# Seven landing buffers for the adjacency tiles, degrees from the diagonal of the banks, and a store by groups

### What does this kernel compute?

```python
def _L0_gnn_ref(feat, A, W):
    A_hat = A + jnp.eye(N, dtype=A.dtype)
    d = jnp.sum(A_hat, axis=1)
    dinv = 1.0 / jnp.sqrt(d)
    A_norm = dinv[:, None] * A_hat * dinv[None, :]
    feat_agg = A_norm @ feat
    agg = jax.nn.relu(feat_agg @ W)
    norm = jnp.linalg.norm(agg, axis=1, keepdims=True)
    return agg / jnp.maximum(norm, EPS)
# its feed-forward layer: 30 steps of h + 0.01 tanh(h), silu, layer norm, h @ W.T + b
# the other layers reuse A (row sums, inverse roots) and end in the last expert layer's x
```

### Which lines change?

Seven landing buffers take the place of four: the five buffers of the work area, the tile `xn`, and a part of `rows_flat`, both unused at that time. The transfer of x goes first in the queue and the five small transfers go between adjacency tiles 4 and 5; VectorE's three small operations on them move behind the ninth tile. TensorE does 32 matmuls of ones before the first tile. The degrees are no longer copied as a row and turned: for each group VectorE multiplies the bank by the identity, reduces along each tile and adds 1, and GpSimd takes the inverse roots group by group. VectorE scales the features before it finishes the first layer's small weights, and TensorE's fill is 12 matmuls, not 8. The result is stored in one transfer per group and one for the partial tile, each group's after its last addition.

```diff
--- before.py
+++ after.py
@@ -37,6 +37,7 @@
 SLOTS = (E1 * NT + BLOCKS) * P
 ROW = P + 2
 RING = 7
+LOADS = 7
 EARLY = len(GROUPS[0]) + len(GROUPS[1])
 FULL = -(-(TOP_K * P * EARLY - E1 * (P - 1)) // P)
 
@@ -213,14 +214,12 @@
 
         s_small = sem("small_loaded")
         s_x = sem("x_loaded")
-        s_adj = [sem(f"adj_loaded{i}") for i in range(4)]
+        s_adj = [sem(f"adj_loaded{i}") for i in range(LOADS)]
         s_adj_hi = sem("adj_hi_ready")
         s_adj_lo = sem("adj_lo_ready")
         s_adj_out = sem("adj_lo_stored")
         s_consts = sem("constants_ready")
         s_deg_row = sem("degree_rows_summed")
-        s_deg_sb = sem("degree_row_copied")
-        s_deg_col = sem("degree_columns_done")
         s_deg = sem("degrees_ready")
         s_dinv = sem("inverse_roots_ready")
         s_f0_m = sem("f0_scaled_weight")
@@ -327,12 +326,12 @@
         s_bnr = sem("bn_roots")
         s_exp = [{k: sem(f"l{n}_{k}") for k in ("w1_loaded", "even_loaded", "odd_loaded", "w1_hi", "w1_lo", "product1", "hidden1", "product2", "hidden2",
                                                 "product3", "column", "accumulated")} for n in (2, 3)]
-        s_final = sem("result_ready")
         s_out = sem("out_stored")
         s_dve = sem("vector_order")
         s_act = sem("scalar_order")
         s_pool = sem("gpsimd_order")
 
+        LOAD = [*R, xn[:], *(rows_flat[:, TP * n:TP * (n + 1)] for n in range(LOADS - len(R) - 1))]
         lo_flat = adj_lo[:].rearrange("p k c -> p (k c)")
         KS = [adj_lo[:, HEADS + v, :] for v in range(KV_HEADS)]
         QH, QL, KHL = (adj_lo[:, HEADS + KV_HEADS + 1 + n, :] for n in range(3))
@@ -462,15 +461,16 @@
 
         @block.sync
         def _(sp):
-            for t, src in ((ident, "ident"), (f0_wt, "f0_wt"), (f0_lnw, "f0_lnw"), (f0_lnb, "f0_lnb"), (f0_b, "f0_b")):
-                sp.dma_start(t[:], d[src]).then_inc(s_small, 16)
             sp.dma_start(x[:].rearrange("p (t c) -> p t c", c=P),
                          d["x"].rearrange("(t p) c -> p t c", p=P)).then_inc(s_x, 16)
 
             for k in range(NT):
-                if k >= 4:
-                    sp.wait_ge(s_adj_lo, k - 3)
-                sp.dma_start(R[k % 4][:], d["adj_t"][k * P:(k + 1) * P, :]).then_inc(s_adj[k % 4], 16)
+                if k == LOADS - 2:
+                    for t, src in ((ident, "ident"), (f0_wt, "f0_wt"), (f0_lnw, "f0_lnw"), (f0_lnb, "f0_lnb"), (f0_b, "f0_b")):
+                        sp.dma_start(t[:], d[src]).then_inc(s_small, 16)
+                if k >= LOADS:
+                    sp.wait_ge(s_adj_lo, k - LOADS + 1)
+                sp.dma_start(LOAD[k % LOADS][:], d["adj_t"][k * P:(k + 1) * P, :]).then_inc(s_adj[k % LOADS], 16)
             for t, src in ((gnn_w, "gnn_w"), (l1_bias, "l1_bias"), (l2_scale, "l2_scale")):
                 sp.dma_start(t[:], d[src]).then_inc(s_small, 16)
             for t, src in SMALL2:
@@ -578,23 +578,22 @@
 
 
             pe.wait_ge(s_consts, 2)
+            for _ in range(32):
+                mm(PS[7][:, 0:P], ones_r[:], ones_r[:], start=True, stop=True)
             for k in range(NT):
                 pe.wait_ge(s_adj_hi, k + 1)
                 pe.wait_ge(s_adj_lo, k + 1)
                 for g in range(NG):
                     mm(PS[g][:, 0:WIDTH[g]], ones_r[:], adj_hi[:, k, COLS[g]], start=(k == 0), stop=False)
                     last = mm(PS[g][:, 0:WIDTH[g]], ones_r[:], adj_lo[:, k, COLS[g]], start=False, stop=(k == NT - 1))
-            last.then_inc(s_deg_row, 1)
+                    if k == NT - 1:
+                        last.then_inc(s_deg_row, 1)
 
             pe.wait_ge(s_f0_m, 2)
             mm(PS[7][:, 0:P], mean_w[:], f0_m[:], start=True, stop=True)
             mm(PS[7][:, P:2 * P], f0_lnb_b[:], f0_wt[:], start=True, stop=True).then_inc(s_f0_mm, 1)
-
-            pe.wait_ge(s_deg_sb, 1)
-            for t in range(NT):
-                last = mm(PS[6][:, t:t + 1], R[4][0:1, t * P:(t + 1) * P], ones[0:1, 0:1], start=True, stop=True)
-            last.then_inc(s_deg_col, 1)
-            fill(3, 8)
+            fill(3, 12)
+            pe.wait_ge(s_deg, NG)
 
             def aggregate_after_reload():
 
@@ -1087,13 +1086,8 @@
                 act.wait_ge(s_act, order[0])
 
             for k in range(NT):
-                act.wait_ge(s_adj[k % 4], 16 * (k // 4 + 1))
-                nc.scalar.activation(adj_hi[:, k, :], R[k % 4][:], ACT.Copy).then_inc(s_adj_hi, 1)
-            act.wait_ge(s_deg_row, 1)
-            for g in range(NG):
-                ins = nc.scalar.activation(R[4][0:1, COLS[g]], PS[g][0:1, 0:WIDTH[g]], ACT.Copy)
-            ins.then_inc(s_deg_sb, 1)
-
+                act.wait_ge(s_adj[k % LOADS], 16 * (k // LOADS + 1))
+                nc.scalar.activation(adj_hi[:, k, :], LOAD[k % LOADS][:], ACT.Copy).then_inc(s_adj_hi, 1)
             def hi_part(n):
                 for g in range(NG):
                     act.wait_ge(s_feat, NG * n + g + 1)
@@ -1437,9 +1431,9 @@
                 c = slice(GROUPS[g][0], GROUPS[g][-1] + 1)
                 pool.wait_ge(s_var, g + 1)
                 link(nc.gpsimd.tensor_tensor(rs[:, c], mv[:, c, 1], power[:, c], ALU.pow))
-            pool.wait_ge(s_deg, 1)
             for g in range(NG):
                 c = slice(GROUPS[g][0], GROUPS[g][-1] + 1)
+                pool.wait_ge(s_deg, g + 1)
                 nc.gpsimd.tensor_tensor(dinv[:, c], deg1[:, c], power[:, c], ALU.pow).then_inc(s_dinv, 1)
                 pool.wait_ge(s_dinv, g + 1)
                 nc.gpsimd.tensor_tensor(rss[:, c], rs[:, c], dinv[:, c], ALU.mult).then_inc(s_rstd, 1)
@@ -1537,7 +1531,7 @@
 
             def adj_tile(k):
                 dve.wait_ge(s_adj_hi, k + 1)
-                nc.vector.tensor_tensor(adj_lo[:, k, :], R[k % 4][:], adj_hi[:, k, :].bitcast(F32), ALU.subtract).then_inc(s_adj_lo, 1)
+                nc.vector.tensor_tensor(adj_lo[:, k, :], LOAD[k % LOADS][:], adj_hi[:, k, :].bitcast(F32), ALU.subtract).then_inc(s_adj_lo, 1)
 
             def norm_stats(src, update=None, after=None):
 
@@ -2078,26 +2072,35 @@
 
             dve.wait_ge(s_consts, 1)
             nc.vector.tensor_copy(ones_r[:], ones[:]).then_inc(s_consts, 1)
-            dve.wait_ge(s_small, 5 * 16)
-            link(nc.vector.tensor_copy(ident_r[:], ident[:]))
-            nc.vector.tensor_scalar(f0_m[:], f0_wt[:], f0_lnw[:, 0:1], None, ALU.mult).then_inc(s_f0_m, 1)
-            nc.vector.tensor_scalar(f0_lnb_b[:], f0_lnb_b[:], f0_lnb[:, 0:1], None, ALU.mult).then_inc(s_f0_m, 1)
             dve.wait_ge(s_x, 16)
             norm_stats(x)
             for k in range(NT):
+                if k == NT - 2:
+                    dve.wait_ge(s_small, 5 * 16)
+                    link(nc.vector.tensor_copy(ident_r[:], ident[:]))
+                    nc.vector.tensor_scalar(f0_m[:], f0_wt[:], f0_lnw[:, 0:1], None, ALU.mult).then_inc(s_f0_m, 1)
+                    nc.vector.tensor_scalar(f0_lnb_b[:], f0_lnb_b[:], f0_lnb[:, 0:1], None, ALU.mult).then_inc(s_f0_m, 1)
                 adj_tile(k)
+
+            for g in range(NG):
+                n = len(GROUPS[g])
+                c = slice(GROUPS[g][0], GROUPS[g][-1] + 1)
+                own = R[4][:, COLS[g]].rearrange("p (t c) -> p t c", c=P)
+                dve.wait_ge(s_deg_row, g + 1)
+                link(nc.vector.tensor_tensor(own, PS[g][:, 0:WIDTH[g]].rearrange("p (t c) -> p t c", c=P),
+                                             ident[:].unsqueeze(1).to_broadcast([P, n, P]), ALU.mult))
+                link(nc.vector.tensor_reduce(deg[:, c], own, AX.X, ALU.add))
+                nc.vector.tensor_scalar(deg1[:, c], deg[:, c], 1.0, None, ALU.add).then_inc(s_deg, 1)
+
+            features(0, 0)
 
             dve.wait_ge(s_f0_mm, 1)
             link(nc.vector.tensor_tensor(f0_m[:], f0_m[:], PS[7][:, 0:P], ALU.subtract))
             link(nc.vector.tensor_tensor(f0_b[:], f0_b[:], PS[7][:, P:2 * P], ALU.add))
             nc.vector.tensor_scalar(f0_m[:], f0_m[:], GAIN, None, ALU.mult)
             nc.vector.tensor_scalar(f0_b[:], f0_b[:], GAIN, None, ALU.mult).then_inc(s_f0_w, 1)
-            dve.wait_ge(s_deg_col, 1)
-            nc.vector.tensor_copy(deg[:], PS[6][:, 0:NT])
-            nc.vector.tensor_scalar(deg1[:], PS[6][:, 0:NT], 1.0, None, ALU.add).then_inc(s_deg, 1)
-            dve.wait_ge(s_deg, 1)
+            dve.wait_ge(s_deg, NG)
             nc.vector.reciprocal(rdeg[:], deg1[:])
-            features(0, 0)
 
             dve.wait_ge(s_dinv, NG)
             for g in range(NG):
@@ -2156,16 +2159,17 @@
                     ins = nc.vector.scalar_tensor_tensor(tile(R[2], t), tile(PS[3 + g], t % 4), rdeg[:, t:t + 1], l1_bias[:], ALU.mult, ALU.add)
                 ins.then_inc(s_pre, 1)
             later_layers()
-            nc.vector.engine_nop().then_inc(s_final, 1)
 
         @block.sync
         def _(sp):
-            sp.wait_ge(s_final, 1)
             full = NT - 1
```

(9 more changed lines are left out.)

### What does the profiler show before the change?

The page is one execution under the profiler, slowest core; times in us unless marked ns, Lnnn a source line. Parts: engine busy times, 40 slices in busy tenths (PEclk is TensorE's granted clock), DMA queues, the critical chain, the costliest instruction groups (busy, mean ns, idle before and its releaser), DMA issues.

```text
span 807.7 us, 12717 instructions
## 1 busy us (share of the span) xinstructions
PE 644.4 (80%) x3503; PEld 495.6 (61%) x3503; DVE 508.4 (63%) x2012; ACT 390.2 (48%) x869; POOL 311.7 (39%) x363
## 2 busy tenths in 40 slices
PE   3696577777777769777979987889949889898996
PEld 2585455555555558655635443779938667776775
DVE  6523999999999991685747765545541645624454
ACT  4403577777777731425377554534411346203564
POOL 2032899999999960360000313154430100100000
PEclk9889799999999989978899998799979999996999
DMA  7871910000000000001111131511253000000011
GB/s 268 281 344 58 365 46 0 0 0 0 0 0 0 0 2 0 13 0 34 37 35 54 37 95 49 214 54 57 55 228 162 4 14 26 17 1 6 20 30 41
DMA packets 25684, 53.49 MB, mean 66 GB/s; under 512 B 5018, under 2 KB 21996, under 8 KB 25004
## 3 DMA queue, kind: packets, MB, share of 16 engines
q1 hardware_dynamic: 24012, 49.62, 17.9%
q0 software_dynamic: 1632, 3.37, 1.2%
HBM read 40.99 MB, written 19.96 MB: 75 GB/s over the span
## 4 chain that ended last, share of the span: by engine, by line
PE 48%; POOL 17%; DVE 13%; issue 11%; ACT 4%; DMA 4%; SPq 1%; POOLq 0%; DVEq 0%; ACTq 0%
POOL rss L1465 12%; POOL work L1460 4%; PE bank L1042 4%; PE bank L1048 4%; PE bank L662 4%; PE bank L777 3%; PE bank L658 3%; DMA work<-in_adj_t 3%; PE bank L659 3%; PE bank L571 2%; PE bank L874 2%; PE bank L949 2%; PE bank L909 2%; PE bank L716 2%; DVE mxc L1896 2%
## 5 line engine op out<-in xcount | busy, mean ns | idle before, releaser
L693 PE MATMUL bank<-ident,work 128*128 128x128 f32 x330 | 63.4, 297 | 67.9 <-ACT work L1130 65.4
L1460 POOL TENSOR_TENSOR work<-work 128x384 f32<-128x384 f32 x120 | 112.3, 936 | 6.1 <-ACT work L1126 4.6
L687 PE MATMUL bank<-f_m,work 128*128 128x128 f32 x660 | 103.1, 291 | 0.0
L1465 POOL TENSOR_TENSOR rss<-mv,power 128x3 f32<-128x3 f32 x120 | 99.4, 828 | 1.4 <-DVE mv L2137 1.4
L2125 DVE SCALAR_TENSOR_TENSOR work<-bank,rss,f_b 128x128 f32<-128x128 f32 x330 | 94.4, 339 | 6.0 <-POOL rss L1465 5.0
L687 PEld LDWEIGHTS bank<-f_m,work 128*128 128x128 f32 x660 | 84.0, 193 | 11.6 <-ACT work L1134 7.9
L1126 ACT ACTIVATE work<-work 128x384 f32<-128x384 f32 x120 | 59.5, 496 | 65.2 <-DVE work L2125 58.6
L693 PEld LDWEIGHTS bank<-ident,work 128*128 128x128 f32 x330 | 34.7, 143 | 90.7 <-ACT work L1130 78.3
L1358 ACT ACTIVATE work<-bank,pcol 128x512 f32<-128x512 f32 (+1 forms) x84 | 60.9, 741 | 32.6 <-PE bank L718 26.4
L2132 DVE BATCH_NORM_STATS2 stats<-work 128x6 f32<-128x128 f32 x330 | 74.4, 278 | 0.0
L1666 DVE SCALAR_TENSOR_TENSOR x<-bank,wcol,x 128x128 f32<-128x128 f32 x154 | 43.5, 344 | 35.7 <-PE bank L1048 35.6
(11 more groups left out here) (334 smaller groups left out, 1422.2 us busy)
## 6 DMA issues: line engine op xcount, KB each, us to landing
work<-in_adj_t SPq DMA_DIRECT2D x11, 704.0 KB, 6.4
adj_lo_store<-adj_lo SPq DMA_DIRECT2D x1, 7744.0 KB, 22.4
slots_store<-in_slots SPq DMA_DIRECT2D x1, 7735.0 KB, 27.5
adj_lo<-adj_lo_store SPq DMA_DIRECT2D x2, 2816.0 KB, 16.4
w_both<-in_moe_w SPq DMA_DIRECT2D x16, 171.0 KB, 2.5
work<-in_moe_w SPq DMA_DIRECT2D x16, 171.0 KB, 2.4
adj_lo<-adj_lo_store SPq DMA_DIRECT2D x3, 704.0 KB, 9.3
work<-slots_store SPq DMA_DIRECT2D x29, 65.0 KB, 1.8
```

What stands on the lines that cost most here:

```text
L687: last = mm(tile(PS[NF + g], n), tile(R[2], t), f0_m[:], start=True, stop=True)
L693: last = nc.tensor.transpose(tile(PS[g], n), tile(R[0], t), ident[:])
L1460: nc.gpsimd.tensor_tensor(R[0][:, c], R[0][:, c], R[1][:, c], ALU.add).then_inc(s_h1, 1)
L1465: nc.gpsimd.tensor_tensor(rss[:, c], mv[:, c, 1], power[:, c], ALU.pow).then_inc(s_hr, 1)
```

### How fast was the old version?

| what | value |
|---|---|
| median of 3 runs | 806.45 us (801.82 to 808.02) |
| the profiled execution | 809.57 us, span 807.7 us |
| TensorE busy | 644.4 us (80%) |
| VectorE busy | 508.4 us (63%) |
| ScalarE busy | 390.2 us (48%) |
| GpSimd busy | 311.7 us (39%) |
| mean granted TensorE clock | 0.922 |

### Faster or slower?

The edit saved 0.97% of the run time.

| | before | after |
|---|---|---|
| median | 806.45 us (13 runs) | 796.64 us (13 runs) |
| lowest to highest | 798.71 to 812.24 us | 792.22 to 801.78 us |
| ratio, with its 95% interval | | 0.9903 (0.9875 to 0.9931) |
| the profiled execution, and its span | 809.57, 807.7 us | 794.84, 793.0 us |

The kernel became faster by 1.0% as the ratio of the runs has it, and by 9.8 us as the medians have it; the ratio lies on the border between "faster by over 1%" and "within 1%".

A forecast was written before the change was run, and what follows sets the result against it. The prediction took the first 47 us (waits for adjacency tiles, then the degree path) and the last 5 us as what the change shortens: 806.5 - 12 - 1.5 = 793 us, 8 times in 10 between 788 and 799.5.

The forecast's parts named there:

- faster by over 1%: Outcome class for the whole kernel's time against the kernel before; the prediction gave it a chance of 0.85.
- within 1%: Outcome class for the whole kernel's time against the kernel before; the prediction gave it a chance of 0.11.
- Loading: First stretch, waiting for adjacency tiles: VectorE's low parts end near 28 us against 36.2, about 8 us gained.
- The sum: Loading estimate: x statistics end near 8.3 us, then eleven tiles at 1.70 us plus 0.9 us of moved small operations.
- the 35 us of the forecast: Predicted start of the first product, against 47.02 us before: 12 us, 8 from loading and 4 from the degrees.
- Seven buffers: Adjacency loading: with four buffers the chain twice falls back to a transfer, for 6.36 and 7.29 us; seven avoid this.
- TensorE keeps up behind VectorE: Degree matmuls during loading: added matmuls bring TensorE to about 1.3 us a tile, ending about 1.5 us behind VectorE.
- Degrees: Degree path before the first product: copies and 22 small matmuls (3.98 us) give way to VectorE passes; 4 us gained.
- Store: End of the kernel: with only the last group outstanding, 1.5 us comes off the 5.2 us from store to end.
- All of it reaches the end: Behind the first product TensorE works without a break, so the whole 12 us of earlier start shortens the kernel.
- The rival, a TensorE at 1.2 GHz through all of the loading: Loading: eleven tiles at 2.48 us end at 37 us, later stages meet a lower clock: 817 us; chance of slower 0.04.
- the 13.5 us: Whole predicted gain: 12 us from the earlier first product and 1.5 us from the store, taking 806.5 to 793 us.

### Why was the prediction right, and where it was too large?

The forecast was 793 us, between 788 and 799.5; the kernel took 796.64 us where it had taken 806.45. The main cause of the measured gain, as the traces show it, is that the first product with the adjacency matrix starts 9.1 us earlier, at 37.94 us instead of 47.02, and that the end follows the last addition 1.7 us sooner. Of the 9.1 us, 5.35 come from the loading and 3.7 from the degrees.

- **Loading, right in mechanism, mis-sized: 8 us forecast, 5.35 measured.** The forecast had VectorE finish the low parts near 28 us; it finished at 30.85. The step that failed is the price of the five small transfers. The sum charged their 0.9 us on VectorE and nothing for their way through the queue. They hold 193 KB, which at the 420 GB/s of the tiles beside them would be 0.5 us; the tile behind them came 4.57 us after the one ahead, where 1.74 is the rule, so they cost 2.83 us. With the five issued behind the last tile instead, the gap was gone (1.74 us to the same tile), and the first product started at 34.94 us, which is the 35 us of the forecast. The Trainium skill, "DMA: Bandwidth & Descriptors", section "Measured (HBM→SBUF, 128 partitions, SWDGE, issued from GpSimd)", says that transfers under 64 KB are dominated by their descriptors. The trace agrees in that the five cost six times what their bytes would; but only two of them (0.5 KB each) lie under that size, the other three hold 64 KB, all were issued by another engine than the page's, and no run shows which of the five cost how much.
- **Seven buffers: right.** The forecast had the waits for a buffer to come free disappear. With four buffers put back alone, the chain of waits fell back to a transfer twice, for 6.41 and 6.54 us, and the degree matmuls ended at 36.08 us instead of 32.50. So 3.6 of the 5.35 us belong to the number of buffers (1.2 of them by way of TensorE's clock at the last tile, granted 0.50), and the other 1.8 us remain with four, where x still goes first; that the order of the transfers gives them is argued, not shown.
- **TensorE keeps up behind VectorE: right in the outcome (it ended 1.65 us behind VectorE, 1.5 forecast), wrong in the reason, so in part luck.** The forecast relied on the 32 matmuls of ones to bring the clock up. Without them the degree matmuls ended at 32.45 us, with them at 32.50; both begin at the slow pace. TensorE catches up because, once at full pace, it needs about 1.3 us for a tile that arrives every 1.74.
- **Degrees: right, 4 us forecast, 3.7 measured** (from the last degree matmul to the first product, 9.17 us before and 5.44 after). With the old way (a row copied by ScalarE and turned by 22 small matmuls) put back into the changed kernel, that stretch was 8.2 us, so the new way is worth 2.8 us there. The other us of the old 9.17 is the clock: the 22 small matmuls took 3.98 us before, at a mean granted clock of 0.62, and 2.99 us at 0.85 in that run.
- **Store: right, 1.5 us forecast, 1.74 measured**; with the old store put back the end lay 5.27 us behind the last addition, with the new one 3.52.
- **"All of it reaches the end" held only in part.** The path won 10.8 us between the two traces; the ratio of the runs, times the time before, says 5.6 to 10.1. The forecast had no term for TensorE standing idle for 2.2 us ahead of the first product. Of four profiled executions with that idle time (the changed kernel, and variants of it with the small transfers last, with the old store and without the 32 matmuls), three show the granted clock fall to 0.50 within 1.3 us of the first product, and the stage from there to the 30 steps of the first feed-forward layer takes 38.4 us instead of 36.85: 1.5 us given back. The changed kernel's own trace shows no fall. Eight more matmuls that only keep TensorE busy, with the small transfers last, left 0.43 us idle, and that stage took 36.85 us in the one trace; so the idle time is the likely cause, not a shown one. What the rest of the difference is stays open: the long stages behind that layer, with the same code, took 511.4 us in the profiled execution before, 507.9 in that of the changed kernel and 506.9 to 511.7 in the variants, at mean granted clocks of 0.89 to 0.91: a spread of 4.8 us, more than most steps here won.
- **The rival, a TensorE at 1.2 GHz through all of the loading (817 us), did not happen.** Its time was not added up from measured numbers: the loading would have ended at 37 us, no later than before, and the price of the clock behind it was a guess. The slow pace held from 10.6 to 16.3 us and again from 23.8 to 26.7, behind 2.1 us of idle time that ended at 22.0.

The range held. The chance of 0.85 for "faster by over 1%" leaned on all of the 13.5 us (1.7%) reaching the end; the path won 10.8 us (1.3%), of which a part could be given back, and the measured 1.0% lies on the border.

### What carries over to other kernels?

Price a small transfer in a queue of large ones by the time that it delays the tiles behind it, not by its bytes (here 2.83 us for five, where the bytes are worth 0.5), and put it where the queue has nothing urgent behind it. When a change brings TensorE's work forward, look at the idle time that now stands right ahead of its longest dense stretch: three of four traces here gave back 1.5 us of the gain there by the clock. Judge matmuls issued to warm TensorE by the pace of the real work behind them: here 32 of them, with 1.7 us between them and that work, bought nothing; no run brought them closer. And where executions of one kernel differ by 10 us, as here, read steps of 2 to 4 us from traces, not from the times of a few runs.

### What did the runs show of the hardware that was not expected?

- 32 matmuls of 128 columns, busy for 7.09 us from 1.78 to 8.87 us, did not leave TensorE at full pace at 10.60 us; the profile's granted clock says 1.00 there, and only the 0.43 us per 512 columns tells the slow pace.
- 2.2 us of idle time ahead of the first product were followed by a granted clock of 0.50 in three of four profiled executions, at once or within 1.3 us; 1.14 us (four buffers) and 0.43 us (longer fill) were not, in one execution each.
- The transfers of 704 KB kept 415 to 420 GB/s with up to seven of them in the queue; five small ones among them brought the rate to 250 GB/s for 2.9 us, in which it was 418 GB/s with the five behind the last tile.
